# Four-layer transformer slice on eight cores: the row maximum moved into the stacked queries, a new instruction order, and a split between GpSimd and TensorE for summing ScalarE's expert products

## The chip, the cores and the metric

The kernel runs on the 8 cores of one Trainium2 chip. Each core works on 4 of the 32 sequences, and no data passes between cores. The metric is the device time of the slowest core in microseconds.

## The reference

`x` is 32 sequences of 128 tokens by 128 features, `ctx` has the same shape. Four layers follow each other, each gated by the tanh of a scalar:

```
x = x + tanh(g_xattn[0]) * L0_xattn(layernorm(x), ctx, ctx)     # 16 heads of 8, causal softmax attention
x = x + tanh(g_ffn[0])   * L0_ffn(layernorm(x))                 # 20 experts, the 2 with the highest gate
x = x + tanh(g_xattn[1]) * L1_xattn(layernorm(x), ctx, ctx)     # 16 heads of 8, causal linear attention
x = x + tanh(g_ffn[1])   * L1_ffn(layernorm(x))                 # 128 -> 512 -> 512 -> 128, weights +1/-1
```

In the softmax attention each row of scores has its maximum taken off ahead of the exponential. In the mixture a gelu layer gives 20 logits; the softmax weights of the highest two are kept and the others set to zero; then `y = sum over e of gate_e * (x @ We_e + be_e)`. In the linear attention `phi(q) = elu(q) + 1`, and the output is `sum over earlier keys of (phi(q) . phi(k)) v / (phi(q) * cumsum(phi(k)))`.

## The kernel before

All 4 sequences of a core lie in SBUF at once: `X` is 128 tokens x 4 sequences x 128 features. Sequences 0 and 1 are half 0, sequences 2 and 3 half 1. Every engine has its instruction list written out by hand at the end of its block, and semaphores join the lists; there is no scheduler. So an instruction that waits holds up all that stands behind it on its engine.

**Softmax attention.** Queries and keys are split in a high and a low f16 part and stacked by DMAs into `Qst` and `Kst` (rows of one head: high, low, high, and a row of constants for the causal mask). For each sequence `b` and each pair of the four places `i`, TensorE's `maxima` writes scores with the query on the partitions (line 1005, mask on line 1010) to `S0`, `S1`; VectorE reduces them to `negmax` (line 682, 16 reductions). `maxima_turned` transposes `negmax` of a sequence to `M0` (line 1018) and ScalarE copies it to `mT` (line 297). `scores` writes the scores with the key on the partitions to `S2`, `S3` (line 1032), and adds the negative maximum with matmuls against a selector `sel` (line 1039). ScalarE takes the exponential (line 305), GpSimd masks it (line 507), and `weigh_values` multiplies it with the values and with ones (line 1058) into `P0` (half 0) or `P1` (half 1). VectorE's `attention_out` inverts the sums (line 687) and multiplies (line 688), TensorE projects (line 1066), and `attention_added` gives the new `X` of a half (line 695). `moments`, GpSimd's `inverse_deviation` (line 469) and `normalise` (line 634) make the normalised `xn`, which TensorE transposes (line 954).

**Mixture.** ScalarE's `experts_high` scales four experts' weights and rounds them to f16 (lines 292, 293), GpSimd's `experts_low` takes the remainder (line 513). `mixture_input` does the same to the transposed input (lines 310, 311). `gate` is the chain of small VectorE instructions that ends in `gates4` (line 741). A product is one sequence times four experts: three matmuls of 512 columns (lines 1086 to 1088). VectorE scales and adds 8 experts of half 0 and 12 of half 1 straight to `X` (`mix`, line 763). ScalarE scales the others into `MIX` (`scaled_products`, line 341), GpSimd adds them up (`fold`, lines 530, 531, 534), and VectorE's `mixed` adds the gated bias (line 775) and two folded tiles (line 778) of each half, which ends the mixture (`x2_ready`).

**Linear attention and last layer.** `queries1_min`, `_exp`, `_phi`, `_high`, `_low` make the queries of a half, DMAs stack them, `linear_scores`, `weigh_keys` (line 1160), `linear_out` (line 812) and `linear_added` (line 818) end a half. `denominators` (lines 561, 562) and `reciprocals` (line 800) give the divisor, and `key_sums` the running sums. `mlp_first`, `_second`, `_third` are the last layer.

TensorE also runs matmuls whose output nobody reads, `keep_warm` (line 1129) and `keep_clock` (line 1124), to have its clock granted in full.

## Time and profile before

| | |
|---|---|
| median of 3 runs | 123.0 us (121.41 to 125.01) |
| time of the profiled execution | 122.9 us |
| its span, slowest core (core 5) | 121.2 us |
| spans of the 8 cores | 115.5 to 121.2 us |
| busy in the span of core 5: TensorE | 102.2 us |
| VectorE | 80.4 us |
| ScalarE | 57.5 us |
| GpSimd | 52.6 us |

The span runs from the first to the last instruction of a core; 1.7 us of the profiled execution lie around it. TensorE's busy time holds the matmuls that only keep the clock.

### The profile page before, as it was taken

What the parts mean: (1) busy time and instruction counts of PE and PEld (TensorE: products, weight loads), DVE (VectorE), ACT (ScalarE), POOL (GpSimd) and SP (SyncE); (2) the same over time, 40 slices, a digit from 0 to 9 for tenths busy, and PEclk for the clock granted to TensorE, in tenths of its full rate; (3) what the DMA queues carried; (4) which work ended last, traced back from release to release, by engine and by line L of the source; (5) the groups of instructions that cost most, each with busy time, mean ns of one, the idle gap of its engine ahead of it and who ended that gap; (6) DMA issues with size and microseconds to landing.
All of it is one profiled execution on the core that took longest, in us unless ns stands there. A gap on an engine that the chain in (4) does not pass through costs nothing.

```text
span 121.2 us, 2767 instructions; the slowest of 8 cores (115.5 to 121.2 us)
## 1 busy us (share of the span) xinstructions
PE 102.2 (84%) x1066; PEld 60.5 (50%) x1066; DVE 80.4 (66%) x215; ACT 57.5 (47%) x136; POOL 52.6 (43%) x105
## 2 busy tenths in 40 slices
PE   5899996866998996999389999998979785897981
PEld 1166464636766765453142334444433543695960
DVE  4354079690077763499999576996788978947541
ACT  0444600547748448399569287502125933413330
POOL 7755560745629546006305739560507914420000
PEclk9999999555589999999965799999999999999997
DMA  2893322990000000000000000000101000000001
GB/s 67 195 268 96 101 86 60 308 345 9 5 3 5 3 5 0 0 5 0 0 0 0 0 0 0 0 0 5 46 22 41 24 5 0 0 5 0 9 34 43
DMA packets 5048, 5.44 MB, mean 45 GB/s; under 512 B 748, under 2 KB 4588, under 8 KB 4908
## 3 DMA queue, kind: packets, MB, share of 16 engines
q1 hardware_dynamic: 4508, 4.34, 12.2%
q10 hardware_dynamic: 528, 0.93, 2.5%
q8 instruction: 8, 0.13, 0.4%
q14 instruction: 4, 0.03, 0.1%
HBM read 3.44 MB, written 0.26 MB: 31 GB/s over the span
## 4 chain that ended last, share of the span: by engine, by line
PE 38%; DVE 22%; DMA 12%; ACT 10%; issue 8%; POOL 5%; SPq 2%; DVEq 0%; POOLq 0%
DMA We<-in_We 8%; PE P L1058 4%; DMA WA<-in_wa 4%; PE P L1160 3%; DVE xn L634 3%; DVE rden L687 3%; PE S L1191 3%; ACT MIX L341 3%; POOL rstd L469 2%; PE S L1039 2%; PE S L1086 2%; DVE X L763 2%; PE M L1066 2%; PE M L940 2%; PE P L1129 2%
## 5 line engine op out<-in xcount | busy, mean ns | idle before, releaser
L682 DVE TENSOR_REDUCE negmax<-S 128x4 f16<-128x512 f32 x16 | 10.3, 681 | 9.4 <-PE S L1010 9.4
L1124 PE MATMUL M<-WH,XH 128*128 128x512 f16 x65 | 14.9, 380 | 0.0
L507 POOL TENSOR_SCALAR_AFFINE_SELECT EX<-EX 128x512 f32<-128x512 f32 x16 | 10.2, 663 | 8.7 <-ACT EX L305 8.7
L341 ACT ACTIVATE MIX<-S,gates 128x128 f32<-128x128 f32 x40 | 11.1, 377 | 3.6 <-PE S L1088 3.5
L305 ACT ACTIVATE EX<-S 128x512 f32<-128x512 f32 x16 | 8.7, 595 | 8.5 <-PE S L1039 8.5
L469 POOL TENSOR_TENSOR rstd<-veps,halfneg 128x2 f32<-128x2 f32 x8 | 5.7, 714 | 14.8 <-DVE veps L629 14.7
L763 DVE SCALAR_TENSOR_TENSOR X<-S,gates,X 128x128 f32<-128x128 f32 x28 | 9.2, 344 | 3.1 <-PE S L1088 2.8
L634 DVE TENSOR_SCALAR xn<-X,mv,rstd 128x128 f32<-128x128 f32 x16 | 7.7, 524 | 4.3 <-POOL rstd L469 4.3
L513 POOL TENSOR_TENSOR WL<-We,WH 128x512 f16<-128x512 f32 x5 | 5.9, 1175 | 10.2 <-ACT WH L293 10.2
L530 POOL TENSOR_TENSOR MIX<-MIX 128x512 f32<-128x512 f32 x5 | 6.3, 1267 | 8.8 <-ACT MIX L341 8.7
L1124 PEld LDWEIGHTS M<-WH,XH 128*128 128x128 f16 x65 | 6.1, 98 | 7.3 <-issue 0.3
L1129 PE MATMUL P<-still 128*128 128x512 bf16 x19 | 7.8, 533 | 1.5 <-DVE still L844 1.5
L1039 PE MATMUL S<-mT,sel 128*128 128x128 f16 x64 | 6.2, 254 | 2.5 <-ACT mT L297 2.5
L1086 PE MATMUL S<-WH,XH 128*128 128x512 f16 x17 | 7.1, 420 | 1.4 <-DVE X L763 1.1
L1087 PE MATMUL S<-WL,XH 128*128 128x512 f16 x17 | 7.2, 424 | 0.0
L1058 PE MATMUL P<-EX,Vpad 128*32 128x128 f32 x128 | 7.1, 296 | 0.0
L1088 PE MATMUL S<-WH,XL 128*128 128x512 f16 x17 | 7.1, 416 | 0.0
L1058 PE MATMUL P<-EX,OnesPad 128*32 128x128 f32 x128 | 6.9, 291 | 0.0
L1039 PEld LDWEIGHTS S<-mT,sel 128*128 128x128 f16 x64 | 4.6, 114 | 3.9 <-ACT mT L297 3.3
L544 POOL TENSOR_SCALAR_AFFINE_SELECT EX<-EX 128x512 f32<-128x512 f32 x8 | 4.9, 636 | 1.9 <-ACT EX L364 1.8
L954 PE MATMUL M<-idf,xn 128*128 128x128 f32 x12 | 2.5, 292 | 3.6 <-DVE xn L634 3.6
L364 ACT COPY EX<-S 128x512 f32<-128x512 f32 x8 | 4.4, 588 | 2.3 <-PE S L1146 2.2
(221 smaller groups left out, 227.6 us busy)
## 6 DMA issues: line engine op xcount, KB each, us to landing
We<-in_We SPq DMA_DIRECT2D x1, 1280.0 KB, 9.9
Qst<-QS SPq DMA_DIRECT2D x12, 64.0 KB, 1.9
kbits<-in_kbits SPq DMA_DIRECT2D x1, 448.0 KB, 7.6
WB<-in_wb ACTq DMA_DIRECT2D x1, 400.0 KB, 7.2
Kst<-KS SPq DMA_DIRECT2D x6, 64.0 KB, 1.9
Vst<-VS SPq DMA_DIRECT2D x3, 128.0 KB, 8.0
X<-in_x SPq DMA_DIRECT2D x2, 128.0 KB, 4.0
ctxT<-in_ctxT ACTq DMA_DIRECT2D x2, 128.0 KB, 4.2
```

What stands on the lines that cost most here:

```text
L305: A.activation(EX[n % (2 * PLACES)][:, :, :].rearrange("s q t -> s (q t)"), AB[i % 2][:, :], ACT.Exp)\
L341: last = A.activation(MIX[SFIRST[h] + k][:, j, e * D:(e + 1) * D], AB[j][:, e * D:(e + 1) * D], ACT.Identity, scale=gates4[:, HB * h + j, ...
L469: g.tensor_tensor(rstd[:, half], veps[:, half], halfneg[:, half], ALU.pow).then_inc(S["ln_rstd"], 1)
L507: g.affine_select(out=ex[:, :, :], in_=ex[:, :, :], compare_op=ALU.is_ge, fill=0.0, base=0, pattern=[[0, QUADS], [1, T]], channel_multipli ...
L634: last = v.tensor_scalar(xn[:, b, :], X[:, b, :], mv[:, b, 0:1], rstd[:, b:b + 1], ALU.subtract, ALU.mult)
L682: vb.later(v.tensor_reduce(negmax[:, b, i, 0:QUADS], VB[i % 2][:, :].rearrange("t (q s) -> t q s", q=QUADS), AX.X, ALU.max, negate=True))
L763: ins = v.scalar_tensor_tensor(X[:, b, :], XP[n % len(XP)][:, e * D:(e + 1) * D], gates4[:, b, x:x + 1], X[:, b, :], ALU.mult, ALU.add)
L1039: last = mm(AB[i % 2][:, cols(q)], sel[:, k:k + 1].broadcast_to([128, T]), mT[:, b, :], start=False, stop=q == QUADS - 1)
L1058: last = mm(P[h][quad(q), at:at + T], lhs, EX[n % (2 * PLACES)][:, q, :], start=(j, part, i) == (0, 0, 0), stop=(j, part, i) == (HB - 1, 1 ...
L1086: mm(ps[:, :], XH[:, cols(b)], high, start=True, stop=False)
L1124: mm(M0[:, :], XH[:, cols(0)], WH[:, 0:EQ, :].rearrange("d e n -> d (e n)"), start=True, stop=True)
L1129: mm(ps[:, :], still[:, 0:128], still[:, :], start=True, stop=True)
```

## The change

**The maximum in the stack.** `sel`, its DMA and its matmuls are gone. `negmax` is laid out so that its transpose falls on a row of `Qst` (row 19 of each 32) that is otherwise zero, while the same row of `Kst` holds 1. `maxima_turned` now copies `Qst` of the sequence through an identity matmul of 512 columns and adds four transposes of `negmax`; ScalarE's `maxima_placed` writes the whole 128x512 tile back to `Qst`. `scores` is then one matmul per head, and all of it waits for that copy.

**Attention by sequence.** `weigh_values` puts sequence 0 and 2 in `P0`, 1 and 3 in `P1`, and `attention_out` works on one sequence. VectorE's and TensorE's lists alternate pairs of maxima with other work.

**Casts.** `experts_high` is one ScalarE instruction; the scaling of `We` in f32 moves to GpSimd's `experts_low`. `mixture_input` rounds straight from PSUM, and the gate's hidden layer waits only for its f32 half (`x2_full`).

**The sum of ScalarE's products.** Half 0 keeps `fold` on GpSimd. Half 1 has no folds: TensorE's `folded` adds each 128x128 product to the bias in `P1` with f32 identity matmuls (4 calls of 4), so `mixed(1)` is one addition.

**Order.** The lists of all engines are rearranged from the attention to the start of the last layer. The WB load goes ahead of the two mask loads.

```diff
             def experts_high(k):
-                step(A.activation(We[:, span, :], We[:, span, :], ACT.Copy, scale=SCALE1))
-                A.copy(WH[:, span, :], We[:, span, :]).then_inc(S["we_high"], 1)
+                A.activation(WH[:, span, :], We[:, span, :], ACT.Copy, scale=SCALE1).then_inc(S["we_high"], 1)
...
-            def maxima_turned(b):
+            def maxima_placed(b):
                 act.wait_ge(S["mT_ps"], b + 1)
-                A.copy(mT[:, b, :], M0[:, cols(b)]).then_inc(S["mT_ready"], 1)
+                A.copy(Qst[:, :, cols(b)], M0[:, :].rearrange("r (q t) -> r q t", q=QUADS)).then_inc(S["mT_ready"], 1)
...
-                step(A.activation(X2T[:, hcols(h)], M0[:, hcols(h)], ACT.Copy, scale=SCALE1))
-                A.copy(XH[:, hcols(h)], X2T[:, hcols(h)]).then_inc(S["x2_hi"], 1)
+                A.activation(X2T[:, hcols(h)], M0[:, hcols(h)], ACT.Copy, scale=SCALE1).then_inc(S["x2_full"], 1)
+                A.activation(XH[:, hcols(h)], M0[:, hcols(h)], ACT.Copy, scale=SCALE1).then_inc(S["x2_hi"], 1)
...
             def experts_low(k):
+                step(g.tensor_scalar(We[:, span, :], We[:, span, :], SCALE1, None, ALU.mult))
                 g.tensor_tensor(WL[:, span, :], We[:, span, :], WH[:, span, :], ALU.subtract).then_inc(S["we_low"], 1)
...
             inverse_deviation(1, 0)
+            pool.wait_ge(S["normed"], HALVES + 1)
+            experts_low(2)
             experts_low(3)
             inverse_deviation(1, 1)
+            pool.wait_ge(S["normed"], 2 * HALVES)
             experts_low(4)
             for k in range(SQUADS[0]):
-                fold(0, k)
-            fold(1, 0)
+                fold(k)
             inverse_deviation(2, 0)
-            fold(1, 1)
...
+                last = v.tensor_tensor(x, x, P[h][:, 0:HW], ALU.add)
+                if h == 0:
+                    for k in (1, 2):
                         step(last)
+                        dve.wait_ge(S["mix_folded"], k)
+                        last = v.tensor_tensor(X[:, half, :], X[:, half, :], MIX[k][:, :, 0:D], ALU.add)
...
-                mm(M0[:, cols(b)], negmax[:, b, :, :].rearrange("t i c -> t (i c)"), idh[:, :], start=True, stop=True)\
-                    .then_inc(S["mT_ps"], 1)
+                mm(M0[:, :], idh[:, :], Qst[:, :, cols(b)], start=True, stop=False)
+                for q in range(QUADS):
+                    last = mm(M0[:, cols(q)], negmax[:, b % 2, q, :, :].rearrange("t i c -> t (i c)"), idh[:, :],
+                              start=False, stop=q == QUADS - 1)
+                last.then_inc(S["mT_ps"], 1)
...
+            def folded(h, k, j):
+
+                pe.wait_ge(S["ab_free"], MAXES + (SFIRST[h] + k) * HB + j + 1)
+                end = (k, j) == (SQUADS[h] - 1, HB - 1)
+                for x in range(EQ):
+                    last = mm(P[h][:, cols(j)], idf[:, :], MIX[SFIRST[h] + k][:, j, x * D:(x + 1) * D], start=False, stop=end and x == EQ - 1)
+                if end:
+                    last.then_inc(S["bias_ps"], 1)
```

The order moves at three places that matter below. The first is TensorE in the attention, sequence 1's first pair of scores, before:

```order
L1018 MATMUL M<-idh,negmax 128x128
L1032 MATMUL S<-Qst,Kst 128x128 x8
L1039 MATMUL S<-mT,sel 128x128 x8
L986 MATMUL M<-triT,phiK 128x128 x4
L1058 MATMUL P<-EX,Vpad 32x128 x4
L1058 MATMUL P<-EX,OnesPad 32x128 x4
```

and the same place in the changed kernel:

```order
L1026 MATMUL M<-Qst,idh 128x512
L1028 MATMUL M<-idh,negmax 128x128 x4
L1067 MATMUL P<-EX,Vpad 32x128 x4
L1067 MATMUL P<-EX,OnesPad 32x128 x4
L1067 MATMUL P<-EX,Vpad 32x128 x4
L1067 MATMUL P<-EX,OnesPad 32x128 x4
L1045 MATMUL S<-Qst,Kst 128x128 x8
```

The selector matmuls are gone, the key sums have moved to the end of the attention, and the values of the sequence before now stand between the turned maximum and the scores that need it.

The second is TensorE at the end of the mixture, from half 1's bias to its queries, before:

```order
L1119 MATMUL P<-WB,gT 128x256
L1124 MATMUL M<-WH,XH 128x512 x20
L954 MATMUL M<-idf,xn 128x128 x2
L1133 MATMUL P<-xnT,WB 128x256
L1124 MATMUL M<-WH,XH 128x512 x24
L954 MATMUL M<-idf,xn 128x128 x2
L1133 MATMUL P<-xnT,WB 128x256
```

and in the changed kernel:

```order
L962 MATMUL M<-idf,xn 128x128 x2
L1130 MATMUL P<-WB,gT 128x256
L1139 MATMUL P<-MIX,idf 128x128 x4
L1095 MATMUL M<-WH,XH 128x512
L1096 MATMUL M<-WL,XH 128x512
L1097 MATMUL M<-WH,XL 128x512
L1155 MATMUL P<-xnT,WB 128x256
L1095 MATMUL S<-WH,XH 128x512
L1096 MATMUL S<-WL,XH 128x512
L1097 MATMUL S<-WH,XL 128x512
L1139 MATMUL P<-MIX,idf 128x128 x4
```

The 44 matmuls that only keep the clock have gone from here, the transposes of half 0 stand ahead of the last products, and the identity sums stand among these.

The third is VectorE from half 1's query minimum to the first half's output of the linear attention and past it, before:

```order
L786 TENSOR_SCALAR qmin<-P,WA 128x256
L790 SCALAR_TENSOR_TENSOR phiQ<-P,colq,qmin 128x256
L795 SCALAR_TENSOR_TENSOR QS<-phiQ,QS 128x256
L807 TENSOR_TENSOR EX<-S,triT 128x512 x4
L800 RECIPROCAL rden<-rden 128x256
L812 TENSOR_TENSOR On<-P,rden 128x256
L818 TENSOR_TENSOR X<-XB,M 128x256
```

and in the changed kernel:

```order
L806 TENSOR_TENSOR EX<-S,triT 128x512 x2
L785 TENSOR_SCALAR qmin<-P,WA 128x256
L799 RECIPROCAL rden<-rden 128x256
L789 SCALAR_TENSOR_TENSOR phiQ<-P,colq,qmin 128x256
L794 SCALAR_TENSOR_TENSOR QS<-phiQ,QS 128x256
L811 TENSOR_TENSOR On<-P,rden 128x256
L817 TENSOR_TENSOR X<-XB,M 128x256
```

Half 0's scores now come ahead of half 1's queries. Further down, `mlp_outer_weights` (lines 824 to 827) has moved from the attention to just behind `moments(3, 0)`, `reciprocals(1)` to just ahead of the first `relu_low`, and TensorE has 16 clock matmuls between `project_out(0)` and `linear_scores(2, 0)`.

## Rows read from the trace of the kernel before

**Rows 1.** Cores: span, mean granted TensorE clock (1 is 2.4 GHz).

```profile
core 0: 119.1 us, clock 0.912
core 3: 115.5 us, clock 0.964
core 5: 121.2 us, clock 0.909
```

**Rows 2.** The page's line of TensorE's granted clock, 40 slices, core 5.

```profile
PEclk9999999555589999999965799999999999999997
```

**Rows 3.** Timeline of core 5, stage marks: start us, us, engine, line.

```profile
14.97 0.40 PE L1005 MATMUL S<-Kst,Qst 32*128 32x128 f16 x8
...
48.56 0.44 PE L954 MATMUL M<-idf,xn 128*128 128x128 f32 x2 [1.20 <-DVE xn L634]
...
56.97 0.39 DVE L741 SCALAR_TENSOR_TENSOR gates<-Gweights,red,Gfirst 128x20 f32<-128x20 f32 x2
...
67.22 0.39 DVE L741 SCALAR_TENSOR_TENSOR gates<-Gweights,red,Gfirst 128x20 f32<-128x20 f32 x2
...
83.70 0.88 DVE L778 TENSOR_TENSOR X<-X,MIX 128x256 f32<-128x256 f32 x2
...
96.77 0.42 DVE L812 TENSOR_TENSOR On<-P,rden 128x256 f32<-128x256 f32 x1 [0.26 <-PE P L1160]
...
105.51 0.42 DVE L812 TENSOR_TENSOR On<-P,rden 128x256 f32<-128x256 f32 x1 [0.22 <-PE P L1160]
```

**Rows 4.** Attention on core 5, timeline of VectorE, ScalarE and TensorE.

```profile
18.25 1.29 DVE L682 TENSOR_REDUCE negmax<-S 128x4 f16<-128x512 f32 x2 [0.76 <-PE S L1010]
...
26.93 0.63 ACT L292 ACTIVATE We<-We 128x512 f32<-128x512 f32 x1 [1.60 <-DMA We<-in_We]
...
35.81 1.39 ACT L280 COPY Kpad<-phiK 128x128 f32<-128x128 f32 x4
...
28.43 1.04 PE L1039 MATMUL S<-mT,sel 128*128 128x128 f16 x8 [2.17 <-ACT mT L297]
```

**Rows 5.** Groups by line and shape: busy us, mean ns of one, idle before.

```profile
L507 POOL TENSOR_SCALAR_AFFINE_SELECT EX<-EX 128x512 f32<-128x512 f32 x16 | 10.2, 663 | 8.7 <-ACT EX L305 8.7
...
L305 ACT ACTIVATE EX<-S 128x512 f32<-128x512 f32 x16 | 8.7, 595 | 8.5 <-PE S L1039 8.5
...
L530 POOL TENSOR_TENSOR MIX<-MIX 128x512 f32<-128x512 f32 x5 | 6.3, 1267 | 8.8 <-ACT MIX L341 8.7
L1039 PE MATMUL S<-mT,sel 128*128 128x128 f16 x64 | 6.2, 254 | 2.5 <-ACT mT L297 2.5
...
L513 POOL TENSOR_TENSOR WL<-We,WH 128x512 f16<-128x512 f32 x5 | 5.9, 1175 | 10.2 <-ACT WH L293 10.2
...
L531 POOL TENSOR_TENSOR MIX<-MIX 128x256 f32<-128x256 f32 x5 | 3.7, 739 | 0.4
L687 DVE RECIPROCAL rden<-P 128x256 f32<-128x256 f32 x2 | 3.5, 1757 | 2.2 <-PE P L1058 2.2
...
L562 POOL TENSOR_SCALAR rden<-rden 128x256 f32<-128x256 f32 x2 | 0.9, 430 | 0.2
```

**Rows 6.** Core 3, TensorE then VectorE: half 1's transposes and the first `reciprocals`.

```profile
54.81 0.44 PE L954 MATMUL M<-idf,xn 128*128 128x128 f32 x2 [0.87 <-DVE xn L634]
...
82.48 1.75 DVE L800 RECIPROCAL rden<-rden 128x256 f32<-128x256 f32 x1
```

**Rows 7.** Core 0, the same two.

```profile
55.12 0.44 PE L954 MATMUL M<-idf,xn 128*128 128x128 f32 x2 [0.86 <-DVE xn L634]
...
86.08 1.75 DVE L800 RECIPROCAL rden<-rden 128x256 f32<-128x256 f32 x1
```

**Rows 8.** Core 5, VectorE: half 0's two additions from `MIX`.

```profile
74.95 1.89 DVE L778 TENSOR_TENSOR X<-X,MIX 128x256 f32<-128x256 f32 x2
```

**Rows 9.** Core 5, TensorE in full clock: f32 128x128 pieces, and 512-column f16 matmuls.

```profile
16.49 1.05 PE L978 MATMUL P<-WB,ctxT 128*128 128x128 f32 x8
...
76.95 4.49 PE L1124 MATMUL M<-WH,XH 128*128 128x512 f16 x20
```

## Prediction before the run

> **What bounds the kernel now.** I read the spans of the cores first, then TensorE's granted clock, then the timeline of core 5 by stages, and the chain of waits last. The cores do the same work and yet differ by 5.7 us [rows 1], and the order of their spans is nearly that of their clocks. Core 5, which sets the time, has its clock at 1.2 GHz (the slices marked 5) for about 12 us in the attention and again for some 6 us in the middle of the mixture; everywhere else it is at 2.4 GHz [rows 2]. The second fall can be priced: cores 3 and 0 reach half 1's transposes 0.3 us apart and VectorE's first `reciprocals` 3.6 us apart [rows 6, 7]; core 3 kept 2.4 GHz between and core 0 did not, so the fall costs 3.3 us.
>
> Between the marks [rows 3] no engine is the bound by itself. In the attention each pair of heads goes VectorE, TensorE, ScalarE, GpSimd, TensorE, and the groups show VectorE's successors waiting: ScalarE stands 8.5 us ahead of its exponentials, GpSimd 8.7 us ahead of its masks [rows 5]. There are two single stalls: ScalarE waits 1.6 us for the expert weights, and because they stand ahead of `mT`'s copy TensorE waits 2.2 us [rows 4]. The mixture is VectorE's chain, with TensorE and GpSimd late at places.
>
> The stages on core 5, from the starts [rows 3] (mixture's end is 83.70 + 0.88): attention 14.97 to 48.56, 33.6 us; to the first gates 56.97, 8.4; to the second gates 67.22, 10.25; to the end of the mixture 84.6, 17.4; to the first `linear_out` 96.77, 12.2; to the second 105.51, 8.7; to the end of the span 121.2, 15.7.
>
> **Attention: 26.8 us for 33.6.** Removed: 64 selector matmuls, 6.2 us of TensorE [rows 5], about half of them between an exponential and what it waits for. Added: per sequence a 512-column identity matmul, 0.22 us (4.49 / 20) [rows 9], and three more transposes of `negmax`, which I take at 0.25 us together. ScalarE's copy grows to a 128x512 tile, 0.6 us as its other instructions of that shape [rows 4]; the 0.9 us of `weigh_values` now queued behind the turned maximum covers it. The f16 weights take one 0.63 us instruction, not two, so ScalarE loses 3.1 us over the kernel and GpSimd gains five scalings of 128x512. Their price: a scaling of 128x256 takes 0.43, the two-input instruction goes from 0.74 to 1.27 when the columns double [rows 5], so 0.43 x 1.27 / 0.74 = 0.74; the ends are 0.43 and 1.27.
> Following ScalarE, which is now latest: VectorE's fourth reduction ends at 19.5 as before [rows 4]. Turn and copy to 20.7, first scores 21.35, two exponentials of 0.6 [rows 5] to 22.45, the key exponential, the second pair to 24.55. Sequence 1: copy at 25.0 to 25.6, exponentials to 27.3. Here `queries_low(1)` now stands behind two reductions on VectorE, and SP's queue holds the We load behind that query's stack, so We lands about 1 us later than the 26.93 of [rows 4], at 27.8; cast to 28.4, exponentials to 29.5. The second scores were ready at 28.0, so the stall is 0.4 us here and holds up nobody else. Sequence 2: the 1.39 us of `Kpad` [rows 4] stand ahead of the copy, so copy to 31.5, exponentials with one cast among them to 34.75. Sequence 3: exponentials to 36.8; here GpSimd is late, with two pairs of masks, a residual and a weight tile behind each other until 37.9, though the masks TensorE needs are done at 36.0. Then values 36.9, projection 37.6, scores 37.95, exponentials 39.05, masks of two times 0.66 less overlap [rows 5] to 40.3, values 40.8, key sums (eight pieces, 1.0 us [rows 9]) to 41.8. Gain 6.8 us. It rests on 2.4 GHz throughout, for which nine clock matmuls stand in the thin first part.
>
> **To the first gates: 7.0 for 8.4.** `attention_out` for one sequence is half of 1.76 us [rows 5], plus its multiplication. Two of four are done in the attention, but the last two and the projection behind them stand in front of the gate: transposed input 42.85, third output 42.9, fourth 44.9, projection 45.6, `X` 46.1, then the gate chain, whose last pair starts 2.7 us later, at 48.8. Gain 1.4.
>
> **To the second gates: 10.85 for 10.25.** ScalarE reaches `mixture_input(1)` only behind `scaled_products(0, 1, 0)`, whose product TensorE computes behind the transposes of half 1. So the f32 input comes at 55.0, the gate's hidden layer 55.6, logits 56.8, last pair of the chain at 59.65. The clock should not fall here, since TensorE idles at most 1.3 us at a time; that gain is in the 10.85, and the stage still loses to ScalarE's new order. Loss 0.6.
>
> **To the end of the mixture: 18.95 for 17.4.** Half 1 loses two folds on GpSimd (each 1.27 + 0.74 us [rows 5]) and two additions on VectorE; TensorE gains 16 identity matmuls, 4 x 0.95 us (1.05 us for four such, less the drain of the last) [rows 9]. But half 0 keeps its folds, and GpSimd reaches the second one only at ScalarE's 58.95: 2.85 us to 61.8, the third 2.05 us to 63.85. VectorE is ready for them at 62.1, so `mixed(0)` ends at 64.3, having waited about 1.2 us. Moments, six scalings, normalising: transposes at 67.5. TensorE's last work ahead of them ends at 62.95, when ScalarE frees its bank. It has no clock matmuls there now: 4.5 us idle. I expect 1.2 GHz when it resumes: core 0's fall in the mixture came after single idle stretches like the 0.86 us ahead of its transposes [rows 7], and this one is five times as long. Bias, four identity sums, one product and `linear_queries(0)` stand in a row behind the transposes, 2.9 us at full clock until the queries start; at half, 2.9 us more: query minimum at 73.55. Twelve scalings and two query steps later VectorE is at 78.2, TensorE's last sum at 77.7, `mixed(1)` at 78.6. Loss 1.55 with the fall, a gain of 1.35 without.
> On this stage VectorE's two additions from `MIX` took 1.89 us while GpSimd folded and 0.88 when it did not [rows 8, 3]. The Trainium skill's SBUF — State Buffer (SBUF: two separate sides) calls the pair of ports that the two share an exclusive lock, taken for a whole instruction. By that rule the first addition of `mixed(0)`, beside the third fold, costs up to 1 us more than I gave it, but it would end inside the wait for that fold, so the sum stays at 64.3; the rule would lengthen it only if the fold were early. The trace agrees with the lock for these additions.
>
> **To the first `linear_out`: 9.2 for 12.2.** The queries of half 0 are stacked ahead of the mixture's end, so their scores run beside half 1's moments. Moments to 79.6, scores of sequences 0 and 1 and half 1's normalising on VectorE to 83.3, transposes 82.5, keys and `linear_queries(1)` to 85.25, query minimum 84.65, reciprocals 1.75, phi and low to 87.8. Gain 3.0.
>
> **To the second: 12.4 for 8.7.** 16 clock matmuls (3.5 us) and then 8 (1.8 us) now stand between the projection at 89.0 and half 0's transposes at 94.8 [rows 9], and VectorE's own way, with `mlp_outer_weights` in it, is at 94.6. From the transposes on the chain is that of before up to `relu_low`, but 1.75 us of `reciprocals(1)` [rows 6] stand ahead of it: `linear_out(1)` at 100.2. Loss 3.7. From there the lists are the same.
>
> **Sum.** -6.8 -1.4 +0.6 +1.55 -3.0 +3.7 = -5.35 us, span 115.85; with the 1.7 us around it 117.55, which I give as 117.5 us. The profiled execution (122.9) is at the median (123.0), so nothing is to be shifted: 117.5 us, 4.5% faster. Under 2%, 2.5 us either way, is about what a measurement of this kernel can't tell from no change.
>
> **The rivals.** *No fall in the 4.5 us gap.* The products and sums keep 2.4 GHz: 2.9 us less, 114.6. For it: core 3 held its clock through the middle of the mixture where core 0 lost it [rows 1, 6, 7], so falls are not certain. Against: the gap is far longer than any there.
> *A second fall.* TensorE idles again for 3 us, from 85.25 to the projection at 88.3, while VectorE computes reciprocals. If it resumes at 1.2 GHz, the 16 clock matmuls, which stand on the path, take up to 3.5 us longer; I take 2.5: 120.0. The Trainium skill's TensorE: Matmul & The Clock Gate (HAM oscillation — how this bites in real kernels) describes this pattern, bursts parted by waits, each paying the slow start again; by it this rival would win over the forecast, and the trace shows two separate falls in one execution [rows 2].
> *Slower than before.* With the selectors gone TensorE has less to do, and the nine clock matmuls may not hold 2.4 GHz. In the mixture 6 us at 1.2 GHz cost 3.3 [rows 2, 6, 7], 0.55 us each. At that rate the 22 us from 19.5 to 41.8 would cost 12 us; I take 7, as TensorE is one of four engines in the loop there. With the second fall that is 127.0. It decides once about 15 us of the attention run at 1.2 GHz; before it was 12 [rows 2].
> *TensorE's sums come last.* The change then does not do what it says, and takes the end of the mixture from GpSimd only to leave it with TensorE. I let the clock recover at about 73, some 6 us after it resumes, as in [rows 2]. If it stays low to the end of the sums, three of the four (2.85 us) and two products (1.3 us) double, and `mixed(1)` waits until 81.2 for 78.6: 120.1.
> *The scaling's price* is no case of its own: GpSimd has 2.5 us between the first fold and the second, so at 1.27 us only the last masks and `rstd(1, 1)` move, 0.9 us together; at 0.43, 0.5 us less.
> *The walk is too slow.* It keeps all of core 5's lateness, whose late weights cost it most; core 0 has the same mean clock and a span 2.1 us shorter [rows 1]. With no fall and 1.5 us of that, 113.
>
> **How the numbers follow.** One fall, 117.5: 0.45. No fall, 114.6 and down to 113: 0.22. Second fall or TensorE's sums last, 120.0: 0.22; half of these cross the 2% line at 120.5 when my errors are added. Low clock in attention as before, 121 to 125: 0.07. Slower, 127: 0.04. The range 113.0 to 121.0 leaves out the last two and the tail below, and takes in the ends of the scaling's price. Faster by over 2%: 0.45 + 0.22 + 0.11 = 0.78; within: 0.11 + 0.07 = 0.18; slower: 0.04.
>
> **What would show it.** In the changed profile: the selector line gone and the clock at full through the attention, half 0's transposes near 42 on the slowest core; gates near 49 and 60; `mixed(0)` waiting about 1 us for GpSimd's third fold; TensorE idle over 4 us ahead of half 0's query transposes and the clock at half behind it; the second `linear_out` later than the first by 12 us. I am wrong if the attention still takes over 30 us, if that gap isn't there, or if the gates come later than before.

## The result, and the profile after

The changed kernel takes 126.9 us (median of 4 runs, 126.4 to 127.5) where the kernel before, beside it on the same chip, takes 122.2. The ratio is 1.041, with a 95% interval of 1.032 to 1.049: slower by 4%. The forecast was 117.5, with a range of 113 to 121. The profiled execution took 126.55 us, its slowest core 124.8. Of every experiment only the executions are compared in which no die ran slower than the other; e1 has two of these, and e12 and e14 have too few for a ratio.

The cores of the changed kernel first (span, mean granted TensorE clock), to set beside [rows 1].

```profile
core 0: 118.9 us, clock 0.971
core 1: 124.8 us, clock 0.904
...
core 5: 124.3 us, clock 0.904
...
core 7: 118.8 us, clock 0.971
```

The line of TensorE's granted clock on core 1, which answers to [rows 2].

```profile
PEclk9999999999999995899998555999975799959999
```

And the same line of core 0, one of the quickest.

```profile
PEclk9999999999999599999999997699999999999999
```

Two losses can be told apart already. The cores with the highest mean clock still end at 118.8 us, 3.3 us above the quickest core before (115.5), so something other than the clock is lost. And the slow cores lie another 6 us behind. The clock of core 1 is low in four places: 47 to 51 us, 68 to 78, 92 to 99 and 109 to 112. Core 0 has two: 38 to 42 us, at the end of the attention, and 73 to 76.

The stage marks on core 1, from its timelines (start us, us, engine, line), as in [rows 3].

```profile
13.53 0.40 PE L1013 MATMUL S<-Kst,Qst 32*128 32x128 f16 x8
...
41.94 0.38 PE L962 MATMUL M<-idf,xn 128*128 128x128 f32 x2
...
50.07 0.76 DVE L740 SCALAR_TENSOR_TENSOR gates<-Gweights,red,Gfirst 128x20 f32<-128x20 f32 x2
...
63.79 1.99 DVE L740 SCALAR_TENSOR_TENSOR gates<-Gweights,red,Gfirst 128x20 f32<-128x20 f32 x2
...
82.76 0.42 DVE L774 TENSOR_TENSOR X<-X,P 128x256 f32<-128x256 f32 x1
```

The two `linear_out` start at 92.10 and 107.48. So the stages are 28.4, 8.1, 13.7, 19.4, 8.9, 15.4 and 17.3 us; predicted were 26.8, 7.0, 10.85, 18.95, 9.2, 12.4 and 15.7. The start was 1.4 us earlier than in the trace of before, and the differences (+1.6, +1.1, +2.9, +0.45, -0.3, +3.0, +1.6) bring the forecast span of 115.85 to 124.8. Most of them come from two sources.

The forecast was made for core 5, whose attention of 33.6 us was the longest before; the others took 30.8 to 32.5. In the changed kernel cores 1 to 5 take 28.4, and cores 0, 6 and 7, whose clock fell there, 29.5 to 29.7.

**GpSimd.** The first is its price for scaling the expert weights, on core 1 (duration in ns: least, median, most). The group that was there before is in [rows 5].

```profile
L509 POOL TENSOR_SCALAR We<-We x5: 1487/1497/1514, 28.9 to 54.3; 128x512 f32<-128x512 f32 x5
```

One costs 1.50 us, not the 0.74 of the prediction and not even its upper end of 1.27. In the attention two of them stand ahead of masks, and TensorE waits for these:

```profile
35.24 1.50 POOL L509 TENSOR_SCALAR We<-We 128x512 f32<-128x512 f32 x1
...
37.92 0.64 POOL L503 TENSOR_SCALAR_AFFINE_SELECT EX<-EX 128x512 f32<-128x512 f32 x1
...
38.62 0.43 PE L1067 MATMUL P<-EX,Vpad 128*32 128x128 f32 x8 [1.69 <-POOL EX L503]
```

On core 0 the same wait has 1.2 GHz behind it (eight pieces in 0.65 us for 0.43), which cores 1 to 5 don't show:

```profile
38.17 0.43 PE L1067 MATMUL P<-EX,Vpad 128*32 128x128 f32 x8 [1.69 <-POOL EX L503]
...
38.76 0.65 PE L1067 MATMUL P<-EX,Vpad 128*32 128x128 f32 x8
```

Then VectorE beside GpSimd. These rows are `XL` of each half and the last three steps of the second gate chain, and below them what GpSimd ran at those times.

```profile
43.33 1.42 DVE L701 TENSOR_TENSOR XL<-X2T,XH 128x256 f16<-128x256 f32 x1 [0.49 <-ACT XH L308]
...
57.13 1.43 DVE L701 TENSOR_TENSOR XL<-X2T,XH 128x256 f16<-128x256 f32 x1 [1.34 <-ACT XH L308]
...
61.93 1.01 DVE L734 TENSOR_SCALAR red<-red,tgm 128x2 f32<-128x2 f32 x1
62.86 0.90 DVE L737 SCALAR_TENSOR_TENSOR Gfirst<-Gmarks,red,Gfirst 128x20 f32<-128x20 f32 x2
63.79 1.99 DVE L740 SCALAR_TENSOR_TENSOR gates<-Gweights,red,Gfirst 128x20 f32<-128x20 f32 x2
```

```profile
43.31 1.15 POOL L510 TENSOR_TENSOR WL<-We,WH 128x512 f16<-128x512 f32 x1
...
57.02 1.26 POOL L527 TENSOR_TENSOR MIX<-MIX 128x512 f32<-128x512 f32 x1
...
61.63 1.29 POOL L527 TENSOR_TENSOR MIX<-MIX 128x512 f32<-128x512 f32 x1 [2.48 <-ACT MIX L338]
63.00 0.73 POOL L528 TENSOR_TENSOR MIX<-MIX 128x256 f32<-128x256 f32 x1
63.80 0.72 POOL L534 TENSOR_TENSOR MIX<-MIX 128x256 f32<-128x256 f32 x1
64.48 1.26 POOL L527 TENSOR_TENSOR MIX<-MIX 128x512 f32<-128x512 f32 x1
```

Read the ends, not the durations. A scale of two numbers per partition (L734) ends at 62.94, and GpSimd's fold beside it at 62.92; L737 ends at 63.76, GpSimd's at 63.73; L740 ends at 65.78, GpSimd's fourth at 65.74. Each ends with GpSimd's instruction. Both `XL` end 0.3 us behind GpSimd's. Against an idle GpSimd the three take about 0.2, 0.4 and 0.4 us (e9 below), `XL` 0.4: on cores 0, 6 and 7, where the first `XL` starts only when the subtraction is over, it takes 0.43, and their first gates come 7.1 us behind the transposes, not 8.1. VectorE's scaled additions, whose input is in PSUM, are not slowed in this way (six in 1.90 us from 51.65, beside a subtraction and a `rstd` on GpSimd, 1.16 and 0.72 us from 51.76). The Trainium skill's SBUF — State Buffer (SBUF: two separate sides) says that the pair of ports goes to whoever starts first "for the whole instruction", and that VectorE needs it for two SBUF inputs or in a two-port mode; the ends above agree.

**TensorE's clock.** The timeline of TensorE on core 1 at its gaps (idle time before, and what ended it).

```profile
45.99 0.71 PE L1075 MATMUL M<-WA,On 128*128 128x128 f32 x4 [2.30 <-DVE On L686]
...
67.51 0.39 PE L1095 MATMUL S<-WH,XH 128*128 128x512 f16 x1 [1.38 <-DVE X L762]
...
68.47 0.63 PE L1095 MATMUL S<-WH,XH 128*128 128x512 f16 x1
...
72.08 0.69 PE L962 MATMUL M<-idf,xn 128*128 128x128 f32 x2 [2.12 <-DVE xn L631]
...
92.56 1.22 PE L1075 MATMUL M<-WB,On 128*128 128x128 f32 x4 [3.18 <-DVE On L811]
93.58 6.09 PE L1146 MATMUL M<-WH,XH 128*128 128x512 f16 x16
...
107.95 0.71 PE L1075 MATMUL M<-WB,On 128*128 128x128 f32 x4 [1.96 <-DVE On L811]
...
109.04 1.06 PE L1213 MATMUL M<-u0l,w 128*128 128x256 f16 x4
...
113.22 0.60 PE L1213 MATMUL P<-u0l,w 128*128 128x256 f16 x4
```

The 16 clock matmuls take 6.09 us; 20 such took 4.49 at full clock [rows 9]. Four of the MLP's matmuls take 1.06 us at 109 and 0.60 at 113, when the clock is back. All stand on the path. The fall in the mixture is there before the gap ahead of half 0's query transposes: it follows two idle stretches of 1.4 us, and the product at 68.47 already takes 0.63 us for 0.39. The fall near 48 us costs nothing that can be seen: core 3 has none there and the same 8.1 and 13.7 us to the gates. A gap does not always bring a fall: core 0 has the same last two and kept its clock behind both, which the next row shows for the first by the projection's 0.71 us.

```profile
91.24 0.71 PE L1075 MATMUL M<-WB,On 128*128 128x128 f32 x4 [3.17 <-DVE On L811]
```

### The profile page after: what moved, and what is told of

Same layout as the page of the kernel before. It is cut to its first block, busy times and chain, and to the rows that moved or that the text cites. A ratio compares the mean times of both kernels' runs of the same rounds, so it can differ in the third digit from the quotient of the medians.

```text
span 124.8 us, 2677 instructions; the slowest of 8 cores (118.8 to 124.8 us)
## 1 busy us (share of the span) xinstructions
PE 98.7 (79%) x1021; PEld 57.5 (46%) x1021; DVE 80.8 (65%) x217; ACT 55.2 (44%) x131; POOL 56.1 (45%) x105
## 4 chain that ended last, share of the span: by engine, by line
PE 38%; DVE 30%; POOL 11%; ACT 7%; DMA 6%; issue 5%; SPq 1%; DVEq 0%
DVE X L762 6%; DMA WA<-in_wa 6%; PE M L1146 5%; POOL We L509 4%; PE P L1067 4%; POOL EX L503 3%; PE S L1213 3%; POOL WL L510 3%; DVE rden L799 3%; DVE xn L631 3%; PE M L1213 3%; DVE XL L701 2%; PE M L1075 2%; DVE negmax L679 2%; DVE EX L806 2%
## 5 line engine op out<-in xcount | busy, mean ns | idle before, releaser
L503 POOL TENSOR_SCALAR_AFFINE_SELECT EX<-EX 128x512 f32<-128x512 f32 x16 | 9.7, 633 | 7.2 <-ACT EX L302 7.2
L509 POOL TENSOR_SCALAR We<-We 128x512 f32<-128x512 f32 x5 | 7.5, 1499 | 7.2 <-ACT WH L290 5.7
L1146 PE MATMUL M<-WH,XH 128*128 128x512 f16 x31 | 9.8, 475 | 0.0
L631 DVE TENSOR_SCALAR xn<-X,mv,rstd 128x128 f32<-128x128 f32 x16 | 5.9, 412 | 4.1 <-POOL rstd L467 4.0
L1151 PE MATMUL P<-still 128*128 128x512 bf16 x19 | 7.2, 499 | 1.5 <-DVE still L843 1.5
L541 POOL TENSOR_SCALAR_AFFINE_SELECT EX<-EX 128x512 f32<-128x512 f32 x8 | 4.9, 637 | 6.2 <-ACT EX L361 6.1
L1097 PE MATMUL S<-WH,XL 128*128 128x512 f16 x17 | 7.6, 450 | 0.0
L806 DVE TENSOR_TENSOR EX<-S,triT 128x512 f32<-128x512 f32 x8 | 5.2, 682 | 3.4 <-PE S L1168 3.4
L558 POOL TENSOR_TENSOR rden<-phiQ,zT 128x256 f32<-128x256 f32 x2 | 1.5, 736 | 13.1 <-DVE phiQ L789 13.1
L1075 PE MATMUL M<-WB,On 128*128 128x128 f32 x8 | 1.9, 381 | 5.1 <-DVE On L811 5.1
L1146 PEld LDWEIGHTS M<-WH,XH 128*128 128x128 f16 x31 | 3.6, 120 | 4.8 <-issue 3.3
```

The costliest lines, as they stand in the source:

```text
L503: g.affine_select(out=ex[:, :, :], in_=ex[:, :, :], compare_op=ALU.is_ge, fill=0.0, base=0, pattern=[[0, QUADS], [1, T]], channel_multipli ...
L509: step(g.tensor_scalar(We[:, span, :], We[:, span, :], SCALE1, None, ALU.mult))
L631: last = v.tensor_scalar(xn[:, b, :], X[:, b, :], mv[:, b, 0:1], rstd[:, b:b + 1], ALU.subtract, ALU.mult)
L806: vb.later(v.tensor_tensor(EX[PLACES * (b % 2) + 2 * pair][:, :, :], VB[pair][:, :].rearrange("s (q t) -> s q t", q=QUADS), triT[:, :].uns ...
L1146: mm(M0[:, :], XH[:, cols(0)], WH[:, 0:EQ, :].rearrange("d e n -> d (e n)"), start=True, stop=True)
```

## The experiments

Stages on the core named, each from its marks (attention from TensorE's first maxima), in us. The core is the slowest, or one that shows the stage as most cores do.

| run | core | attention | 1st gates | 2nd gates | mixture | out 0 | out 1 | end | ratio to before |
|---|---|---|---|---|---|---|---|---|---|
| before | 5 | 33.6 | 8.4 | 10.25 | 17.4 | 12.2 | 8.7 | 15.7 | 1 |
| after | 1 | 28.4 | 8.1 | 13.7 | 19.4 | 8.9 | 15.4 | 17.3 | 1.041 |
| e1 | 1 | 27.0 | 7.2 | 13.7 | 19.6 | 8.9 | 14.1 | 15.6 | 0.985 |
| e2 | 4 | 28.4 | 8.1 | 11.4 | 19.4 | 8.9 | 15.4 | 17.3 | 1.020 |
| e3 | 0 | 28.4 | 8.1 | 13.7 | 16.7 | 8.9 | 12.4 | 15.6 | 0.987 |
| e4 | 5 | 31.8 | 9.2 | 14.4 | 14.4 | 12.2 | 8.7 | 15.7 | 1.017 |
| e5 | 6 | 27.0 | 7.6 | 13.0 | 16.7 | 8.9 | 12.5 | 15.7 | 0.969 |
| e6 | 3 | 27.1 | 7.6 | 12.2 | 19.1 | 8.9 | 12.4 | 15.6 | 0.983 |
| e7 | 3 | 31.2 | 7.6 | 13.8 | 16.7 | 8.9 | 9.6 | 16.7 | 0.983 |
| e8 | 5 | 31.1 | 9.0 | 10.1 | 18.6 | 12.2 | 8.7 | 15.6 | 0.995 |
| e9 | 5 | 27.0 | 7.6 | 11.7 | 17.5 | 8.9 | 12.4 | 15.6 | 0.960 |
| e10 | 1 | 27.4 | 7.6 | 13.0 | 16.6 | 8.9 | 10.8 | 15.6 | 0.947 |
| e11 | 5 | 27.4 | 7.8 | 12.3 | 17.9 | 12.2 | 8.7 | 15.6 | 0.957 |
| e12 | 1 | 27.4 | 7.6 | 12.4 | 17.8 | 8.9 | 10.8 | 15.6 | none |
| e13 | 0 | 27.4 | 7.6 | 12.2 | 17.5 | 8.9 | 9.6 | 15.7 | 0.949 |
| e14 | 5 | 28.4 | 8.1 | 12.4 | 20.5 | 8.9 | 14.0 | 15.6 | none |
| e15 | 0 | 29.5 | 7.1 | 13.7 | 19.5 | 8.9 | 12.4 | 17.3 | 1.020 |

The kernel before had a median of 121.6 to 123.2 us beside these.

**e1, the scaling on ScalarE.**

```diff
-A.activation(WH[:, span, :], We[:, span, :], ACT.Copy, scale=SCALE1)     # ScalarE, + WH
-step(g.tensor_scalar(We[:, span, :], We[:, span, :], SCALE1, None, ALU.mult))   # GpSimd
+step(A.activation(We[:, span, :], We[:, span, :], ACT.Copy, scale=SCALE1))
+A.copy(WH[:, span, :], We[:, span, :])
```

> The changed kernel with one part undone: ScalarE scales a quad of expert weights in place and then rounds it to f16 (two instructions of 128x512), and GpSimd's in-place scaling of the same tile is gone. Theory P (GpSimd's scaling, 1.50 us each in the trace of after, is mis-sized and slows VectorE's two-input f32 instruction XL from 0.41 to 1.42 us while it runs): both XL are back near 0.41, which is 2.0 us on the two gate chains, TensorE's 1.69 us wait for the masks near 37 us shrinks to under 1, ScalarE pays 0.6 us for each of five tiles, about half of it on the path; 2 to 3 us less than after, 124 to 125 us. Theory C (TensorE's clock falls in the gaps are what is lost): the gaps stay, so under 1 us less, 126 to 127. Theory O (the order of the work is what is lost): likewise 126 to 127.

120.9 and 121.3 us, ratio 0.985 [0.976, 0.995]: better than even theory P. The attention lost 1.4 us and the first gates 0.9 (`XL` 0.47); the second `XL` is 0.4 to 1.0, since the first fold still stands beside it on some cores. No core's clock fell in the attention any more, and the last stage is 15.6 on all cores: that fall of the clock is gone as well. The second gates take 13.0 us on five cores and 13.5 to 13.7 on the others, so of their loss 0.7 us is the scaling's and most is not.

**e2, half 0's products summed on TensorE too.** Six calls of `folded(0, k, j)` stand in a row ahead of `gates_turned(1)`; GpSimd's `fold` and VectorE's additions from `MIX` for half 0 are gone.

> The changed kernel, but half 0's products too are summed on TensorE by identity matmuls ahead of the second gates' transposition (24 more f32 matmuls, 0.26 us each at 2.4 GHz, 6.3 us); GpSimd sums nothing and VectorE's two additions from MIX in the first mixed are gone. Theory P (folds beside the second gate chain slow its last five instructions from 1.0 to 4.1 us): they are back at about 1.1, the second gates start 2.8 us earlier, VectorE saves 0.9 us of additions, and TensorE's sums take the place of a gap of 3 us ahead of the second gates' transposition; 3 us less, 124 us. Theory C: the sums fill the gaps at 64 to 68 us as a side effect, so the clock holds there until the next gap; the gain then shows in the stage behind the second gates (19.4 us in after) and not before them: 123 to 125. Theory O: TensorE is now late for the last products of half 1, 127 to 129.

1.020 [1.006, 1.033], 2% less than the changed kernel, with intervals that just touch. The second gates came at 11.4 for 13.7, as theory P said. The mixture stage is 19.4 at full clock on three cores (0, 1 and 4), where e3 gives 16.7 with the folds on GpSimd: there the sums cost the path as much as the fall had. On the other five the clock fell all the same, behind the 2.2 us gap ahead of half 0's query transposes, and the stage takes 21.1 to 22.3. VectorE waited for the row of identity matmuls, here on core 4, and TensorE's row beside it:

```profile
69.21 0.42 DVE L772 TENSOR_TENSOR X<-X,P 128x256 f32<-128x256 f32 x1 [5.21 <-PE P L1130]
```

```profile
63.65 5.52 PE L1130 MATMUL P<-MIX,idf 128*128 128x128 f32 x48
```

**e3, clock matmuls in the gaps.**

```diff
 gate_hidden(0)
+keep_warm(AB[0], 9)
 project_out(1, "o_ready", NB, Wo0, M1, "y_ps")
...
+keep_warm(M0, 6)
 gates_turned(1)
+keep_warm(M0, 5)
 for_vector(1, 1, 1)
 for_scalar(1, 1, 0)
+keep_warm(M0, 9)
 transposes(2, 0, M0)
...
+keep_warm(M0, 13)
 project_out(0, "o1_ready", 1, Wo1, Y1[0], "y1_ps")
...
+keep_warm(M0, 8)
 project_out(1, "o1_ready", 2, Wo1, Y1[1], "y1_ps")
```

> The changed kernel with 50 more bf16 matmuls of 128x512 whose result nobody reads, put where TensorE waited in the trace of after: 9 ahead of the second attention projection, 6 ahead of and 5 behind the second gates' transposition, 9 ahead of half 0's query transposes, 13 ahead of the first linear projection, 8 ahead of the second. Each takes 0.22 us at 2.4 GHz, so each group is a little shorter than its gap. Theory C: the granted clock stays near 1 on all cores, the spans of the cores draw together at or below the 118.8 us of cores 0 and 7, 5 to 6 us less than after: 121 us. Theory P and theory O: the spans of the slow cores fall by the falls' direct cost at most, 2 us, since VectorE and GpSimd and not TensorE hold the chain: 125.

121.2 us, ratio 0.987 [0.980, 0.994], 5% less than the changed kernel. Theory C holds in its numbers, but not on every core: six still have the clock at 1.2 GHz for some 3 us near the end of the attention, which takes 29.6 to 29.8 us there for 28.4. Core 0's clock, and its first projection with the 16 clock matmuls behind:

```profile
PEclk9999999999999999999999999999999999999999
```

```profile
89.51 0.71 PE L1075 MATMUL M<-WB,On 128*128 128x128 f32 x4 [0.27 <-DVE On L811]
90.06 3.62 PE L1146 MATMUL M<-WH,XH 128*128 128x512 f16 x16
```

So the last three falls cost 2.7 us (19.4 to 16.7), 3.0 (15.4 to 12.4) and 1.7 (17.3 to 15.6), 7.4 us on the slowest core; that near 48 us cost none. The second `linear_out` and the end are then those of the prediction within 0.1 us. The second gates are at 13.7 still.

**e4, the order of before behind the first gates**, on all four engines, with the new attention.

> The changed kernel's attention (maximum in the stack, outputs by sequence, scaling on GpSimd) and its first gates, but from there on the order of the kernel before on all four engines, with all five quads of scaled products summed by GpSimd and no identity sums on TensorE. Theory O (the new order behind the attention loses what the attention gains): the attention keeps its gain of 5 us, the stages behind it take what they took before, less a little: 118 to 119 us. Theory C: the clock matmuls of before (20, 24 and 8) stand again in the gaps behind the mixture, so the falls of after go from there: 118 to 120. Theory P: the scalings still cost XL 1 us twice and the masks 1.7 us, the folds are back beside nothing that waits: 121 to 122.

1.017 [1.009, 1.025]; theory O missed. The run was flawed: to leave `mlp_outer_weights` somewhere I had put it between VectorE's reductions, where it takes some 2 us and waits up to 0.9 us for `kbits` (see e7). Behind it the clock fell on all cores (3 to 7 us at 1.2 GHz from about 31), and so the attention kept little: 29.3 to 32.6 us. e11 is its repetition.

**e5, e1 and e3 together.**

> The changed kernel with both edits that gained apart: the scaling of the expert weights on ScalarE, and the 50 clock matmuls in TensorE's gaps. Apart they gave ratios of 0.985 and 0.987 to the kernel before, where the changed kernel has 1.041. If the scaling and the falls of the clock are separate losses, their gains add: the stages are 26.4 (attention), 7.2, 13.0, 16.7, 8.9, 12.4 and 15.6 us, 114 us of span behind the 14 us of the start, so 115.5 to 117 us in all, ratio 0.95. If the scaling's gain came only through fewer falls (its cores fell less often too), the sum is that of the fillers alone, 121.

118.85 us, 0.969 [0.958, 0.980]. The stages are those expected but for the second gates, 13.7 to 14.3 on seven cores, and the slowest core starts at 15.3 for 14, so the time is 1.9 us above the expected 117. Most of the two gains adds; the clock's part of e1's gain is in both. The second gates' 0.7 to 1.3 us more are a new fall: behind the same gap of 2.04 us seven cores are at 1.2 GHz at once or within 2 us, and core 6, with 13.0, is not. Core 0, then core 6:

```profile
51.47 0.61 PE L1095 MATMUL S<-WH,XH 128*128 128x512 f16 x1 [2.04 <-DVE X L762]
```

```profile
53.49 0.39 PE L1095 MATMUL S<-WH,XH 128*128 128x512 f16 x1 [2.04 <-DVE X L762]
```

**e6, e5 with half 0's sums on TensorE, spread between the products.**

> As the run before it in this list (scaling on ScalarE, clock matmuls, less the six ahead of the second gates' transposition), and half 0's products summed on TensorE too, the 24 identity matmuls now spread between the products and not in one row of 5.5 us. Theory P (GpSimd's folds slow the second gate chain and nothing else is wrong with that stage): the stage to the second gates falls from 13.0 to 11, the first mixed waits for TensorE's sums by 2 us where it waited 5.2 in the row of 24, and the end is at 115 us. Theory S (TensorE has no room for the sums in that stage): what the gates gain the first mixed loses, 117 us or more, no faster than the folds on GpSimd.

120.5 us, 0.983 [0.969, 0.997], where e5 has 118.85. Theory S: the second gates gained 0.8 us (12.2 for 13.0 where the clock held in both) and the mixture behind them lost 2.4 (19.1 for 16.7). TensorE has no room for another 5.5 us of sums in that stage.

**e7, e5 with a shorter stage between the two `linear_out`.**

```diff
+mlp_outer_weights()        # VectorE, between the reductions of sequence 2
...
-mlp_outer_weights()
+reciprocals(1)
 linear_scores(2, 0)
...
-keep_clock(16)             # TensorE, behind the first linear projection
+keep_clock(8)
```

> Scaling on ScalarE and the clock matmuls, and the stage between the two linear_out edited: the second reciprocals stand right behind the moments of half 0 where mlp_outer_weights stood, mlp_outer_weights is back in the attention, and 8 clock matmuls stand there for 16. Theory R (in that stage the 16 clock matmuls and the two VectorE pieces stand on the path): the stage falls from 12.4 to 9.5 us, and the time from 116 to 113. Theory N (they fill time that a chain through GpSimd and ScalarE needs anyway): the stage stays within 1 us of 12.4.

0.983 [0.973, 0.993]. Theory R for the stage: 9.6 us for 12.5. But the attention grew to 31.2, for a reason of my own making, on VectorE of core 3:

```profile
28.85 0.15 DVE L824 TENSOR_SCALAR sg<-sg 128x1 f32<-128x1 f32 x1 [1.89 <-DMA kbits<-in_kbits]
```

The reductions of sequences 2 and 3 stood behind that wait. It is 1.9 of the 4.2 us; from 31 to 38 us the clock of this core was at 1.2 GHz (every core fell there), which e5 in the same place does not show. The last stage grew by 1.05, since the 8 fillers ahead of the second projection were now on the path.

**e8, the kernel before with GpSimd's scaling alone.** The lines of e1's diff, the other way round, in the kernel before.

> The kernel before with one part of the change alone: ScalarE rounds a quad of expert weights to f16 straight from the unscaled ones, and GpSimd scales them in place ahead of its subtraction. Theory P (1.50 us for each of five scalings, and VectorE's XL beside them): ScalarE is free 3 us earlier, but GpSimd reaches the masks of sequences 1 and 2 up to 4.5 us later; the attention is 1 to 3 us longer, each XL up to 1 us, the second gates later by 1 to 2: 126 us, ratio 1.03. As I priced it in the prediction (0.74 us each): within 1 us of the kernel before, 122 to 123.

121.7 us, 0.995 [0.987, 1.004]: no difference. A scaling costs 1.51 us there too (median of five on core 5), yet `XL` stays at 0.41 and 0.42, the second gates at 10.1, and the attention is no longer than before. Only the first gates are later, 9.0 us for 8.4 on every core, and the attention of most cores is shorter by as much. My expectation for theory P was wrong: in the old order little waits behind these 7.5 us, so the price is paid only together with the new order.

**e9, e5 with GpSimd's second fold behind the second gates.**

```diff
 pool.wait_ge(S["ab_free"], MAXES + (k + 1) * HB)
+if k == 1:
+    pool.wait_ge(S["gates_ready"], HALVES)
```

> The kernel with ScalarE's scaling and the clock matmuls, and one wait more: GpSimd starts its second fold of half 0 only when the second gates are there. Theory P (the last five instructions of the second gate chain, 1.1 us beside an idle GpSimd, take 4 us because they wait for GpSimd's folds one by one): the stage to the second gates falls from 13.8 to 11.2 us; the folds end 4.8 us behind the gates' end, 2 us later against them than now, so the first mixed waits for the last one and the next stage grows from 16.7 to 18.5; 0.7 us less in all, 118. If the folds are not what slows the chain, the stage stays at 13.8 and the time rises by 2 us, 121.

117.6 us, 0.960 [0.952, 0.969]. The second gates came at 11.7 on six of eight cores, and at 12.3 and 12.8 on the two whose clock fell as in e5; the next stage rose by 0.9, to 17.55. Where the clock held in both, the wait takes 1.3 us off the gates (13.0 to 11.7). The chain on core 0, which answers to the rows of the changed kernel, and GpSimd's fold, which starts only behind it:

```profile
60.47 0.22 DVE L736 TENSOR_SCALAR red<-red,tgm 128x2 f32<-128x2 f32 x1
60.60 0.38 DVE L739 SCALAR_TENSOR_TENSOR Gfirst<-Gmarks,red,Gfirst 128x20 f32<-128x20 f32 x2
61.02 0.39 DVE L742 SCALAR_TENSOR_TENSOR gates<-Gweights,red,Gfirst 128x20 f32<-128x20 f32 x2
```

```profile
61.58 1.27 POOL L529 TENSOR_TENSOR MIX<-MIX 128x512 f32<-128x512 f32 x1 [5.82 <-DVE gates L742]
```

Three instructions took 3.9 us beside the folds and take 1.0 without. For the kernel the wait itself is worth less than the 1.3 us between the times of e9 and e5: 0.4 us in the two stages together where the clock held (13.0 + 16.65 to 11.7 + 17.55), and the intervals of the two ratios overlap. The rest goes with the fall, which seven cores of e5 had and two of e9.

**e10, e7 with its flaws mended**: `mlp_outer_weights` behind `attention_out(1)`, where VectorE waits 3 us, and 2 fillers for 8 ahead of the second projection.

> Scaling on ScalarE and the clock matmuls, the second reciprocals right behind half 0's last moments, 8 clock matmuls for 16 behind the first linear projection and 2 for 8 ahead of the second, and mlp_outer_weights behind the second attention output, where VectorE waits 3 us in the trace and the bits have landed (put between the reductions it waited for them until 28.0 us and made the attention 3 to 6 us longer). The attention stays at 26.4, the stage between the two linear_out is 9.6 as measured in the earlier form, the last stage 15.6 to 15.8: 116 us, ratio 0.945. If the bits' wait was not the cause of the long attention, it is again above 29 and the time 119.

115.9 us, 0.947 [0.937, 0.957], as expected; both kernels are beaten. The stage is 9.6 on seven cores and 10.8 on core 1, where the scores waited 1.4 us for the stacked queries to land: the 16 clock matmuls had covered that too. The second gates are at 13.0 on five cores and at 13.8 to 14.2 on the three whose clock fell ahead of them.

**e11, e4 mended the same way, with ScalarE's scaling.**

> The new attention with the order of the kernel before behind the first gates, as the run with the old order, but the scaling is on ScalarE and mlp_outer_weights behind the second attention output; no clock matmuls beyond those of the kernel before. Theory G (the old order behind the attention was slow there only because three scalings of 1.5 us and the bits' wait stood in it): attention 26.4, first gates 7.2 to 8, second gates 10.5, then 15.7 to 18.5, 12.2, 8.7, 15.7 as before: 112 to 115 us of span, 114 to 117 in all. Theory O2 (the old order does not fit behind the new attention): the second gates take over 12 again and the time is 119 or more.

117.1 us, 0.957 [0.943, 0.971]: between the theories. The second gates are at 11.2 on most cores, not 10.5, and the mixture takes 17.3 behind them, with a fall at about 58 to 61 us; core 6, without it, has 11.2 and 15.7. The new attention with the old order behind it is 8% quicker than the changed kernel, and its interval overlaps that of e5, which has the new order and more clock matmuls.

**e12, all edits**, with `mix(1, 4, 7)` ahead of the first `mixed`.

> All edits together: ScalarE's scaling, the clock matmuls, the short tail, GpSimd's second fold behind the second gates, and VectorE's scalings 4 to 6 of half 1 ahead of the first mixed in place of behind its moments, so that they fill its wait for the folds. If the gains add: attention 26.4, 7.6, 11.2, 17.0, 8.9, 9.6, 15.7, with 14 of start 110.4 us of span, 112.5 in all. If filling the wait doesn't help since TensorE's sums are then late for mixed(1), the fourth stage is 18.5 and the time 114.

115.7 and 115.4 us; the expected 112.5 missed. VectorE waited 1.5 to 1.7 us for a product inside the moved scalings, so nothing was won by the move: the mixture takes 17.6 us on three cores, as in e9 without it, and 19.0 to 19.2 on four, whose clock fell at about 71 us.

**e13, e10 with e9's wait.**

> The run with the short tail (scaling on ScalarE, clock matmuls, reciprocals early) and GpSimd's second fold behind the second gates, VectorE's order unchanged. The fold's wait gave 13.8 to 11.7 us before the second gates and 16.7 to 17.6 behind them: 1.2 us less than the short tail alone, 114.7 us, ratio 0.935. With VectorE's scalings moved ahead of the first mixed this came out at 116.5; if that move is not what cost it, this is 116 too.

115.8 us, 0.949 [0.944, 0.955]: the same as e10. The traces show where the expected 1.2 us went. With the clock high the wait is worth 0.4 us, as in e9. Here the clock fell ahead of the second gates on seven cores (12.2 to 12.7 us for 11.7), where in e10 it had fallen on three; the eighth, core 7, fell in the mixture instead (19.0 for 17.55), waited for its queries as core 1 in e10, and is the slowest. Why the fall comes on more cores here is not shown.

**e14, e9's wait in the changed kernel alone.**

> The changed kernel with the fold's wait alone, its scaling still on GpSimd and its clock falls untouched. Theory P: the stage to the second gates falls from 13.7 to about 11.5 us (XL may still stand beside a scaling or the first fold, 1 us), the next grows by 1, as the edit did with the other two edits in place: 125.5 us where the changed kernel has 126.9. If the collision cost nothing of its own in the changed kernel, since the falls of the clock hide it, the time stays at 127.

Inconclusive in the time: 123.6 us, from one execution. In its profile the second gates are at 12.4 for 13.7 and the mixture at 20.5 for 19.4. The collision costs the gates 1.3 us here, and most of it is given back behind them.

**e15, the changed kernel with one gap filled**, the 13 clock matmuls of e3.

> The changed kernel with 13 clock matmuls in one gap alone, the 3.2 us ahead of the first linear projection. Theory C in its narrow form (each fall has its own gap and its own price, and what is filled there pays there): the 16 clock matmuls behind the projection take 3.6 us for 6.1, the stage between the two linear_out goes from 15.4 to 12.4, and the last stage keeps its 1.7 us only if TensorE still idles 2 us ahead of the second projection; the fall in the mixture stays: 122.5 to 124 us. If falls were set off by the whole kernel's share of work and not by the gap in front, the falls move elsewhere and the time stays within 1 us of 126.9.

123.8 us, 1.020 [1.013, 1.027], as the narrow form of theory C has it. TensorE on core 0, at both projections:

```profile
89.49 2.98 PE L1151 MATMUL M<-still 128*128 128x512 bf16 x13
92.74 0.71 PE L1075 MATMUL M<-WB,On 128*128 128x128 f32 x4 [0.27 <-DVE On L811]
93.28 3.62 PE L1146 MATMUL M<-WH,XH 128*128 128x512 f16 x16
...
105.18 0.71 PE L1075 MATMUL M<-WB,On 128*128 128x128 f32 x4 [1.95 <-DVE On L811]
...
107.42 1.06 PE L1213 MATMUL M<-u0l,w 128*128 128x256 f16 x4
```

The filled gap has no fall behind it on any core and its stage is 12.4 to 12.5; the gap 12 us later is as it was, and on cores 0 and 1 so is the fall behind it, 17.3. The other six cores have that gap too and no fall, so the gap was needed for the fall and not enough for it, and what is filled in one place pays there and not elsewhere.

## Why the prediction was wrong

Two prices on the side of GpSimd and the count of the clock's falls failed, and with them the sign.

**The scaling's price** (attention and "no case of its own"). The term was 0.74 us with ends at 0.43 and 1.27; it measured 1.50. I had scaled a 256-column immediate operation by the growth of a two-input one, and the answer lay outside both. With the scaling back on ScalarE (e1) the attention takes 27.0 for the 26.8 walked through, at full clock on all cores: the walk was right there. In the changed kernel itself the clock held on five cores and fell on three, behind the 1.69 us wait for GpSimd's masks. That the selectors' 6 us were what the attention gained is argued and not shown: no run takes them out alone, and on every core the kernel before also had its clock at 1.2 GHz for 6 us or more of the attention. I also let the rest of GpSimd's lateness hide in 2.5 us ahead of its second fold, but what it moved was the instruction that VectorE's `XL` then waited for. That is 1.0 of the 1.1 us by which the first gates missed (8.1 for 7.0): e1 gives 0.9 back.

**The second gates, 10.85 for 13.7.** I had the port's rule in hand, from [rows 8] and the section of the Trainium skill named above, and applied it only to the additions of `mixed(0)`, where it cost nothing: they took 0.88 us for two, and did not wait for the third fold. The second gate chain, which the new order puts beside the second and third folds, was costed at the durations of an idle GpSimd. `XL` (1.0 us) and two chain steps (1.3 us, the 1.6 us of the last pair come in the next stage) are 2.3 of the 2.9 us missed. e9 and e14 show it for the folds, 1.3 us in each, and e1 for both `XL`. The 11.7 us of e9 is still 0.85 above the forecast; most of that no run explains.

**The clock.** One fall was in the sum, at 2.9 us; it measured 2.7. A second was a rival at 2.5 us with 0.22; it measured 3.0. A third, 1.7 us, was in no case. I treated falls as alternatives, while on core 1 each of these gaps had one, and e15 shows them to be separate. The 3 us gap ahead of the first projection was computed (3.18 measured), and so was the one behind `reciprocals(1)`; from the first I took a chance where the 6 us of [rows 2] gave a price, and the second I did not look at. The fall that was in the sum had the right price and in part the wrong gap: on core 1 it came ahead of the query transposes, and only on cores 0, 6 and 7 behind the 3.1 us gap ahead of them. The Trainium skill's TensorE: Matmul & The Clock Gate (HAM oscillation — how this bites in real kernels) has each burst behind a wait start slow anew. Core 1 agrees, with three falls that cost 2.7, 3.0 and 1.7 us; cores 0 and 7, which resume at 2.4 GHz behind the same gaps of 3.17 and 1.96 us, show that it is not so each time.

**What held.** Without a fall the mixture's stage is 16.7 (16.05 forecast), the first `linear_out` 8.9 (9.2), the second 12.4 (12.4) and the end 15.6 (15.7). The loss of 3.7 us there was real and, as e10 shows, 2.8 of it avoidable. TensorE's idle time ahead of half 0's query transposes was forecast as 4.5 us in one piece and came as 1.4, 1.4 and 2.1.

**The rivals.** The slower case came true by another way, so its 127 is luck: it was built on some 15 us of low clock in the attention, and there were about 4 us, on three cores that are not the slowest. TensorE's sums were not last.

The 0.6 us between forecast and full-clock mixture is largely the folds again: `mixed(0)` ends 5.2 us behind the gates on core 1 (4.65 forecast), with the last pair's 1.6 us in the place of a forecast wait of 1.2.

What stays open: what of the attention's gain is the selectors', what of it the order and what the clock; why the clock falls on one core and not on another behind the same gap; and the 0.85 us of the second gates.

## What to carry to other kernels

When a change moves work between engines, lay the two timelines of GpSimd and VectorE beside each other and look for small SBUF-only instructions of VectorE next to long ones of GpSimd: of a chain of short steps each that needs the ports can pay the rest of a GpSimd instruction. Price TensorE's clock gap by gap and add the falls that stand on the path; a reordering that shortens TensorE's queue opens gaps, and fillers of just their length gave back 5% here. Read the clock on every core, and before comparing a stage of two runs see whether it fell in one of them: part of e9's gain over e5 was that. Never let an operation that waits for a transfer move ahead of a chain without its landing time in hand.

## What the runs showed of the hardware that was not expected

GpSimd's multiplication of a 128x512 f32 tile by a constant takes 1.50 us, more than its two-input subtraction of that shape with an f16 result (1.15) and its f32 addition (1.27). A VectorE instruction on 128x2 elements took 1.01 us because GpSimd was inside a 1.29 us one, and ended within 0.02 us of it. The same gap does not have the same clock behind it on all cores of one execution: ahead of the second projection TensorE idles 1.96 us in the changed kernel and goes on at 1.2 GHz on core 1 and at 2.4 GHz on core 0; in e5, behind 2.04 us, seven cores go on at 1.2 GHz (within 2 us) and one at 2.4, 13.7 to 14.3 us to the second gates against 13.0.
